# Router logits of a mixture-of-experts layer: token tiles as the stationary side, 16 expert columns moving

### Which function is being tuned?

```python
logits = x @ gate_w.T                      # x: 2048 x 512 after layernorm, gate_w: 16 x 512
probs = softmax(logits, axis=-1)
vals, idx = top_k(probs, 2)
vals = vals / sum(vals, axis=-1, keepdims=True)
w = zeros((bs, 16)).at[rows, idx].set(vals)
gate_out = (x @ g.T).reshape(bs, 16, 56)
up_out = (x @ u.T).reshape(bs, 16, 56)
h = silu(gate_out) * up_out
out = einsum('bei,hei,be->bh', h, d_r, w)
```

### What does the change do?

The padded expert tiles shrink to 16 columns and need no zeros, so GpSimd's two memsets go. `router` runs over four tiles of 128 tokens; in each the tokens' high or low part is stationary and the 16 expert columns move, and the sum goes straight to the part of bank `w_ps` that `route` on VectorE reads. `turn_logits`, the copy `lgT` on ScalarE and their semaphores are gone. The counts of the `consts` semaphore are lower, and ScalarE has one wait for `consts` more ahead of the first `route`.

```diff
-        r_hi = buf("r_hi", [P, KT, P], F32R)
-        r_lo = buf("r_lo", [P, KT, P], F32R)
+        r_hi = buf("r_hi", [P, KT, EXPERTS], F32R)
+        r_lo = buf("r_lo", [P, KT, EXPERTS], F32R)
...
-            for r in (r_hi, r_lo):
-                pool.memset(r[:, :, :].bitcast(F32), 0.0).then_inc(s["consts"], 1)
...
             def route(i):
-                act.wait_ge(s["logitsT"], i + 1)
-                act.activation(lgT[:, :], m_ps, ACT.Copy).then_inc(s["lgT"], 1)
...
                 pe.wait_ge(s["lo"], GT * i + GT)
-                for k in range(KT):
-                    ins = product3(pe, m_ps, r_hi[:, k, :], r_lo[:, k, :], xT_hi[:, k, :], xT_lo[:, k, :], k == 0, k == KT - 1)
-                ins.then_inc(s["logitsT"], 1)
-
-            def turn_logits(i):
-                pe.wait_ge(s["lgT"], i + 1)
                 for t in range(GT):
-                    ins = pe.transpose(w_ps[:, t * P:(t + 1) * P], lgT[:, t * P:(t + 1) * P], ident[:, :])
+                    tok = slice(t * P, (t + 1) * P)
+                    for k in range(KT):
+                        ins = product3(pe, w_ps[:, t * P:t * P + EXPERTS], xT_hi[:, k, tok], xT_lo[:, k, tok],
+                                       r_hi[:, k, :], r_lo[:, k, :], k == 0, k == KT - 1)
                 ins.then_inc(s["logits"], 1)
...
                     hidden(g_ps, G_PART, j, "g_done")
-                    if first and j == 0:
-                        turn_logits(i)
...
                     down(i, FT - 2)
                     router(i + 1)
                     down(i, FT - 1)
-                    turn_logits(i + 1)
```

More of the change, by code:

```diff
@@ L619 @@
 class FfnEntry:
-    SEMS = ("set r_in c_in consts eps stats var std rstd xn turned hi lo logitsT lgT logits routed routed2 shifted exped rstep "
+    SEMS = ("set r_in c_in consts eps stats var std rstd xn turned hi lo logits routed routed2 shifted exped rstep "
             "w wT_turned wT g_done u_done w_done silu up hid h_hi h_lo d_done y_added out w_hi w_lo piece_in0 piece_in1 "
@@ L709, in ffn_stage @@
         xT_lo = buf("xT_lo", [P, KT, GROUP], F32R)
-        lgT = buf("lgT", [P, GROUP])
         row = buf("row", [P, 3, GT])
@@ L791, in _ @@
             group(LAST, sums=(1, 3))
-        CONSTS = 5 * run
+        CONSTS = 3 * run
         @block.scalar
@@ L844, in _ @@
                 turn(FIRST, t)
-            act.wait_ge(s["consts"], CONSTS + 2)
             act.wait_ge(s["r_in"], 32)
-            take_hi(act, r_hi[:, :, 0:EXPERTS], r_raw[:, :, :]).then_inc(s["consts"], 1)
+            take_hi(act, r_hi[:, :, :], r_raw[:, :, :]).then_inc(s["consts"], 1)
             for t in range(2, GT):
@@ L852, in _ @@
             act.wait_ge(s["c_in"], 16 * (run + 1))
-            act.wait_ge(s["consts"], CONSTS + 4)
+            act.wait_ge(s["consts"], CONSTS + 2)
             act.activation(spread[:, :], spread_raw, ACT.Copy).then_inc(s["consts"], 1)
             high_w(1)
+            act.wait_ge(s["consts"], CONSTS + 3)
             route(FIRST)
@@ L965, in _ @@
                 low(FIRST, t)
-            dve.wait_ge(s["consts"], CONSTS + 3)
-            take_lo(dve, r_lo[:, :, 0:EXPERTS], r_raw[:, :, :], r_hi[:, :, 0:EXPERTS]).then_inc(s["consts"], 1)
+            dve.wait_ge(s["consts"], CONSTS + 1)
+            take_lo(dve, r_lo[:, :, :], r_raw[:, :, :], r_hi[:, :, :]).then_inc(s["consts"], 1)
             for t in range(2, GT):
@@ L1030, in spread_weights @@
                     pe.wait_ge(s["wT"], i + 1)
-                    pe.wait_ge(s["consts"], CONSTS + 5)
+                    pe.wait_ge(s["consts"], CONSTS + 3)
                 pe.matmul(w_ps, spread[:, j * P:(j + 1) * P], wT[:, :], start=True, stop=True).then_inc(s["w_done"], 1)
@@ L1062, in main @@
                     down(i, FT - 1)
-                    turn_logits(i + 1)
             for t in range(GT):
                 turn(FIRST, t, True)
-            pe.wait_ge(s["consts"], CONSTS + 4)
+            pe.wait_ge(s["consts"], CONSTS + 2)
             router(FIRST)
```

### Where does the old version spend its time?

One profiled execution on the slowest core, in us unless ns is written; L12 is line 12 of the kernel. 1 busy time (PEld: TensorE's weight loads), 2 busy tenths in 40 slices (PEclk: granted clock), 3 DMA queues, 4 the chain that ended last, 5 costly groups with the idle time before them and its releaser, 6 DMA issues. The chain is left out here.

```text
span 1523.0 us, 19915 instructions
## 1 busy us (share of the span) xinstructions
PE 1476.6 (97%) x6940; PEld 1172.5 (77%) x6940; DVE 742.4 (49%) x1368; ACT 491.6 (32%) x1223; POOL 352.9 (23%) x282
## 2 busy tenths in 40 slices
PE   6998999999899999999989999999999989999999
PEld 5886878787667777775778888888888866777776
DVE  6204555556442444318446665665665664334231
ACT  3104877777642222212122112112112133222221
POOL 3001332332262223132002222222212025111111
PEclk9999999999999999999999999999999999999999
DMA  6001000000030011012021111111111111000000
GB/s 252 0 1 42 1 0 0 0 0 1 4 104 28 28 56 55 28 42 69 8 69 42 42 55 49 43 48 55 41 42 36 42 45 63 12 17 28 0 28 28
DMA packets 22768, 57.31 MB, mean 38 GB/s; under 512 B 3184, under 2 KB 3312, under 8 KB 21552
## 3 DMA queue, kind: packets, MB, share of 16 engines
q1 hardware_dynamic: 22704, 56.46, 11.5%
HBM read 52.25 MB, written 4.19 MB: 37 GB/s over the span
## 5 line engine op out<-in xcount | busy, mean ns | idle before, releaser
L1504 DVE SCALAR_TENSOR_TENSOR x_sb<-psum,h_small,x_sb 128x512 f32<-128x512 f32 x256 | 191.7, 749 | 15.3
L55 PE MATMUL psum<-f_xT_hi,f_w_hi 128*128 128x512 f32 x448 | 183.9, 410 | 0.3 <-DVE f_up L873 0.3
L56 PE MATMUL psum<-f_xT_lo,f_w_hi 128*128 128x512 f32 x448 | 176.7, 394 | 0.0
L57 PE MATMUL psum<-f_xT_hi,f_w_lo 128*128 128x512 f32 x448 | 176.2, 393 | 0.0
L79 POOL TENSOR_TENSOR f_hT_lo<-f_hid,f_hT_hi 128x512 fp32r<-128x512 f32 x56 | 72.2, 1289 | 380.3 <-ACT f_hT_hi L74 380.3
L519 POOL TENSOR_TENSOR a_prob<-a_prob,a_rsum 128x512 f32<-128x512 f32 x64 | 67.4, 1053 | 196.7 <-DVE a_rsum L464 196.7
L817 ACT ACTIVATE f_silu<-psum 128x512 f32<-128x512 f32 x56 | 33.4, 597 | 245.9 <-PE psum L57 245.8
L881 DVE TENSOR_TENSOR f_hid<-f_up,psum 128x512 f32<-128x512 f32 x56 | 38.5, 687 | 148.2 <-PE psum L1032 146.7
L55 PEld LDWEIGHTS psum<-f_xT_hi,f_w_hi 128*128 128x128 f32 x448 | 85.0, 190 | 30.2 <-issue 11.9
L55 PE MATMUL psum<-h_q_hi,b_xT_hi 128*128 128x512 f32 x256 | 101.7, 397 | 1.6 <-DVE h_q_lo L79 1.6
L57 PE MATMUL psum<-h_q_hi,b_xT_lo 128*128 128x512 f32 x256 | 100.1, 391 | 0.0
(11 more groups left out here) (212 smaller groups left out, 3184.4 us busy)
## 6 DMA issues: line engine op xcount, KB each, us to landing
f_raw<-in_wB SPq DMA_DIRECT2D x80, 256.0 KB, 2.6
f_raw<-in_ffn_w SPq DMA_DIRECT2D x14, 768.0 KB, 4.4
f_raw<-in_wpT SPq DMA_DIRECT2D x8, 1024.0 KB, 4.8
x_sb<-in_x SPq DMA_DIRECT2D x3, 1024.0 KB, 12.1
out<-x_sb SPq DMA_DIRECT2D x3, 1024.0 KB, 4.3
f_xn<-in_wv SPq DMA_DIRECT2D x8, 256.0 KB, 2.7
f_raw<-in_conv_w SPq DMA_DIRECT2D x2, 768.0 KB, 7.2
x_sb<-in_x SPq DMA_DIRECT2D x4, 256.0 KB, 3.5
```

The source lines that it names most:

```text
L55: pe.matmul(out, w_hi, x_hi, start=first, stop=False)
L56: pe.matmul(out, w_hi, x_lo, start=False, stop=False)
L57: return pe.matmul(out, w_lo, x_hi, start=False, stop=last)
L1504: dve.scalar_tensor_tensor(xt, psum[:, 4 + r, :], prob[:, t % 2, r:r + 1], xt, ALU.mult, ALU.add).then_inc(s["o_added"], 1)
```

### How fast was the old version?

| what | value |
|---|---|
| measured time, median of 2 | 1524.84 us (1524.3 to 1525.38) |
| span of the profiled execution | 1523.0 us |
| TensorE busy (PE) | 1476.6 us, 97%, 6940 matmuls |
| weight loads (PEld) | 1172.5 us, 77% |
| VectorE, ScalarE, GpSimd | 49%, 32%, 23% |
| router matmuls, L55 + L57 + L56 | 13.9 + 13.7 + 13.7 us, 96 matmuls of 512 columns |
| logit transposes, L998 | 4.8 us, 32 of 272 ns |
| copy of the logits on ScalarE, L809 | 8 of 599 ns |
| L532, one moving column on a 128x128 stationary tile | 16, load 192 ns, matmul 251 ns |
| load of a router matmul, L55 | median 188 ns |

### What did the forecast say?

TensorE, busy for 97% of the span, was taken to bound the kernel. From 1524.8 us, six later routers add 13.4 us and the two first ones take off 0.5 us: 1537.7 us, predicted as 1538 us, range 1526 to 1550 us.

### What happened to the run time?

Run time went up by 2.1%.

The kernel after took 1556.61 us (1556.25 to 1556.97), against 1524.84 us before: a ratio of 1.0209, 95% interval 1.0158 to 1.0259. It is slower beyond the noise; whether by more than 2% these runs leave open. The forecast was 1538 us, 1526 to 1550 us.

The account below looks back on a forecast made before the run.

Parts of the forecast that it names:

- TensorE is the limit around the later routers, so longer work goes to the end: At routers of later token groups TensorE never waits, so extra time there goes to the end: 2.2 us each.
- The pace of 0.113 us a matmul, taken from the sixteen one-column products of another stage: In the router, 48 narrow matmuls keep the pace of row L532: 48 x 0.113 = 5.4 us, 2.2 us more.
- The clock at the later routers: Six routers in steady state, each priced at 0.113 us a matmul, give +13.4 us, with no clock fall included.
- many small matmuls pull the clock down: Alternative for the router: this, or 0.14 us a matmul, makes it 1547 us or more; no chance of its own.
- The two first routers hide behind the wait for the routing weights: First router of each stage takes 6.7 to 7.4 us; TensorE's 3.0 us wait takes that up, net 0 to -1 us.

### Why the prediction missed

**The main cause.** The change makes the kernel about 32 us slower, for two reasons of about the same size. The new router is longer even at full clock; and at its 48 matmuls of 16 columns TensorE's clock falls from 2.4 to 1.2 GHz, in or right behind each of the six later routers (three in each of the two expert stages), for part of the router and for the wide matmuls behind it. With 128 moving columns in place of 16, and the same 48 stationary tiles, the clock stayed at 1.00 in and around all six, and the kernel took 1542.04 us, 1.0097 times the kernel before. That is 0.0097 x 1524.8 = 15 us without a fall at the later routers: by the distances between routers 6 x 2.15 = 13 us are their greater length, and the rest lies mostly at the two first routers. It leaves 32 - 15 = 17 us for the clock at the later routers. The mean granted clocks agree, as an estimate: 1555.2 us x (1 - 0.978) = 34 us lost with 16 columns and 1541.1 us x (1 - 0.988) = 18 us with 128, so 16 us between the two; the kernel before lost 1523.0 us x (1 - 0.992) = 12 us. It was no matter of single executions: the mean clock was 0.971 to 0.978 in all six with 16 columns and 0.988 to 0.990 in all four with 128.

**TensorE is the limit around the later routers, so longer work goes to the end: right.** Before, the starts of two neighbouring later routers lie 67.8 us apart; after, 71.5 us in the first expert stage and 73.1 and 74.7 us in the second. VectorE and ScalarE got no faster path that mattered: the copy of the logits on ScalarE that went away was not waited for by TensorE before.

**The pace of 0.113 us a matmul, taken from the sixteen one-column products of another stage: right.** It measured 0.111 us at full clock, and 48 of them 5.3 us with 128 columns, against 5.4 us forecast and 3.2 us before. Six times 2.1 us is 13 us. The Trainium skill, "TensorE: Matmul & The Clock Gate", section "LDWEIGHTS (loading the stationary operand)", gives the time of a load as its number of columns over 1.2 GHz; for 128 columns that makes an estimate of 107 ns. The measured pace at full clock is near it, 0.111 us at 16 and at 128 moving columns. That the load alone sets the pace is not shown: a load of the router is recorded as 192 ns, and four transposes whose stationary tile has only 32 columns (an estimate of 27 ns by the same formula) also come (0.60 - 0.27) / 3 = 0.11 us apart, though in plain f32. Their row, from the kernel before:

```profile
1464.97 0.60 PE L1022 MATMUL psum<-ident,f_wsplit 128*32 128x128 f32 x4
```

**The clock at the later routers: wrong, and the step that failed.** The sum priced all six at the pace of full clock, +13.4 us, and gave no reason why the clock should hold; it had the fall only in the tail ("many small matmuls pull the clock down"), at 1547 us or more. It happened at every one of them. A row of the kernel before cannot show the clock of work that isn't in it: there the router moved 512 columns a matmul. The six later routers cost 28.7 us together in the profiled execution, by the distances between routers and to the end, against 13.4 us forecast; about 13 of them are the greater length, the rest is the clock.

**The two first routers hide behind the wait for the routing weights: wrong, by about 3 us.** It was forecast that a first router takes 6.7 to 7.4 us and the 3.0 us wait of TensorE takes that up, for 0 to -1 us. The wait did take its share (6.0 us in total before, 0.2 us after), but the first router took 10.0 us, as the clock, which had risen again after 3.4 us in the kernel before, stayed at 0.50 through nearly all the narrow ones; the first router of the second stage took 8.2 us. In the first stage the routing chain on VectorE began at 429.27 us and not near 425.8 us. From the start of the first router to the start of the second the kernel lost 1.8 us in one stage and 0.7 us in the other, 2.5 us where up to 1 us of gain was forecast.

**What was shown and what not.** That at the later routers 16 moving columns cost the clock and 128 do not, with the same count of stationary tiles at the same pace, is shown by one change of the width. The added 112 columns are zeros, so it is shown for these only. With only a third of the router's matmuls, 16 and 1.7 us long, the clock stayed and the kernel took 1510.35 us, 1.05% less than before. Wide matmuls nearby did not save it: with the narrow ones four by four between wide ones the kernel took 1566.68 us, and with the router cut in two around a wide stretch of 2.8 us, 1553.48 us. What exactly the clock's control counts, and when in a router it acts, stays open. In two profiled executions of the same changed kernel, the second router lost the clock near its end, about 5 us in, in one, and after 2.3 us in the other. Why a later router of the second expert stage lost more than one of the first (5.9 against 3.7 us) in the execution of 1556.97 us is open too, and likely no more than this: in another execution of the same kernel, of 1566.62 us, two routers of the first stage lost 6.9 us each, and those of the second 5.3, 7.0 and 6.9 us.

### What carries over to other kernels?

When a change makes moving operands narrow on a busy TensorE, cost three things: each matmul with a new stationary tile, which took at least 0.11 us here however few columns it moved; the clock, which can fall while the engine's busy share is 100%; and the wide work that stands behind, which runs at half clock for some microseconds. The side with few columns (here 16 experts) is cheaper as the stationary side: 12 matmuls of 512 columns and four transposes took 3.2 us, 48 of 16 columns took 5.3 to 8.0 us. Before trusting a clock of 1.00 in the rows of the old kernel, ask whether the new work looks like what they measured.

### What did the runs show of the hardware that was not expected?

- The granted clock fell to 0.50 with TensorE busy for 3.30 of 3.30 us and without a wait, in a stretch of 128x16 matmuls; with 128x128 ones at the same pace it stayed at 1.00. The Trainium skill, "TensorE: Matmul & The Clock Gate", section "What's actually happening", says that the gate is set by how busy the array has recently been and knows two states, 1.2 and 2.4 GHz. The two levels agree with the windows here (0.50 and 1.00); the busy time of the profile, full in both kernels, did not tell which of them would keep the clock.
- Once the clock was low, narrow matmuls did not bring it back: the first router, behind a wait of 2.1 us, stayed at 0.51 for 10.0 us, and with 128 columns it stayed at 0.50 from 418.4 to 428.6 us. The same 128 columns kept a full clock at all six later routers, which stand behind busy stretches; at the first router of the second stage, behind such a wait, the clock fell 1.3 us into them.
- At half clock the narrow matmul's pace was 0.213 us, twice 0.111 us within 4%, and the longest recorded load of a router was 338 ns against a median of 192 ns: the load slows with the clock as well.
- Narrow and wide matmuls did not hide each other: one of 512 columns and four of 16 took 0.68 us at full clock, the same as apart (0.23 + 4 x 0.111 us).
